# Second layer norm of a vision block: centring by one fp32 product a span instead of two F32R products of high and low parts

**Profile.** One profiled execution on the slowest core, in us unless ns is written; L12 is line 12 of the kernel. 1 busy time (PEld: TensorE's weight loads), 2 busy tenths in 40 slices (PEclk: granted clock), 3 DMA queues, 4 the chain that ended last, 5 costly groups with the idle time before them and its releaser, 6 DMA issues. The chain is left out here.

```text
span 1001.4 us, 24488 instructions
## 1 busy us (share of the span) xinstructions
PE 923.8 (92%) x6928; PEld 837.8 (84%) x6928; DVE 679.2 (68%) x2493; ACT 648.4 (65%) x2228; POOL 651.0 (65%) x660
## 2 busy tenths in 40 slices
PE   5999969999999999999969965999998998999997
PEld 4888848999999999999959824898998988989987
DVE  1555557777777777777744486778676775777766
ACT  1333349999988999989944342575665765756655
POOL 1444448778888778887755265677685775766665
PEclk9999979999999999999987965999999999999999
DMA  9777224343333344333311002232332322323322
GB/s 338 251 237 242 95 75 142 109 128 133 118 109 109 112 130 135 112 109 109 109 57 79 1 13 76 98 126 99 129 128 93 122 108 97 127 101 125 128 101 93
DMA packets 30634, 120.21 MB, mean 120 GB/s; under 512 B 3578, under 2 KB 15098, under 8 KB 26106
## 3 DMA queue, kind: packets, MB, share of 16 engines
q1 hardware_dynamic: 28440, 113.05, 32.8%
q10 hardware_dynamic: 2018, 5.13, 1.3%
HBM read 112.56 MB, written 5.60 MB: 118 GB/s over the span
## 5 line engine op out<-in xcount | busy, mean ns | idle before, releaser
L1245 POOL TENSOR_TENSOR hidden_lo<-hidden,hidden_hi 128x384 fp32r<-128x384 f32 x216 | 239.1, 1107 | 115.7 <-ACT hidden_hi L1356 114.1
L753 ACT ACTIVATE probs<-probs,neg_max 128x144 f32<-128x144 f32 x576 | 230.9, 405 | 3.0 <-DVE neg_max L849 2.8
L1414 DVE TENSOR_TENSOR silu<-silu,gates 128x384 f32<-128x384 f32 x192 | 127.5, 664 | 90.9 <-ACT silu L1342 59.1
L1342 ACT ACTIVATE silu<-g_ps 128x384 f32<-128x384 f32 x216 | 105.3, 487 | 83.7 <-PE g_ps L1284 82.0
L1356 ACT ACTIVATE hidden_hi<-hidden 128x384 fp32r<-128x384 f32 x216 | 113.3, 524 | 62.3 <-DVE hidden L1385 55.3
L655 PEld LDWEIGHTS attn_ps<-k_sb,y 128*128 128x128 f32 x1024 | 136.5, 191 | 6.6
L655 PE MATMUL attn_ps<-k_sb,y 128*128 128x144 f32 x1024 | 141.8, 287 | 0.0
L589 POOL TENSOR_TENSOR probs<-probs,inv_sum 128x1152 f32<-128x1152 f32 x64 | 135.3, 2114 | 0.0
L849 DVE CUSTOM_DVE_ANT_0 probs<-attn_ps,bias 128x144 f32<-128x144 f32 x512 | 126.6, 299 | 9.0 <-PE attn_ps L655 6.9
L1385 DVE TENSOR_TENSOR hidden<-silu,u_ps 128x384 f32<-128x384 f32 x216 | 119.5, 553 | 14.4 <-PE u_ps L1284 2.6
L753 ACT ACTIVATION_READ_ACCUMULATOR probs<-probs,neg_max 128x1 f32 x576 | 110.3, 192 | 0.0
(11 more groups left out here) (177 smaller groups left out, 2142.2 us busy)
## 6 DMA issues: line engine op xcount, KB each, us to landing
bias<-cb_dram SPq DMA_DIRECT2D x32, 1152.0 KB
gates<-gates_dram SPq DMA_DIRECT2D x48, 768.0 KB, 4.0
patches<-xp SPq DMA_DIRECT2D x32, 858.0 KB, 4.5
bias_rest<-cb_dram SPq DMA_DIRECT2D x64, 72.0 KB
out<-resid ACTq DMA_DIRECT2D x6, 768.0 KB, 3.7
gu_raw<-egu_t SPq DMA_DIRECT2D x1, 2176.0 KB, 8.2
down_raw<-ed_t SPq DMA_DIRECT2D x1, 1088.0 KB, 10.4
cb_dram<-cb_sb SPq DMA_DIRECT2D x64, 4.5 KB
```

The source lines that it names most:

```text
L753: a = act.activation(probs[:, par, m, t, :], probs[:, par, m, t, :], ACT.Exp, bias=neg_max[:, par, m, t:t + 1], scale=-1.0, accum_out=row_ ...
L1245: pool.tensor_tensor(hidden_lo[:, s, :], hidden[:, s % 2, :], hidden_hi[:, s, :].bitcast(F32), ALU.subtract).then_inc(hidden_split, 1)
L1414: dve.tensor_tensor(silu[:, s % 2, :], silu[:, s % 2, :], gates[:, bass.ds(b + s * XC, XC)], ALU.mult).then_inc(gates_free if last else ga ...
```

**Timings so far.**

- median of 3 runs: 1003.63 us (1001.11 to 1007.79)
- profiled execution, its own time: 1003.2 us
- its span: 1001.4 us
- PE busy: 923.8 us (92%), 6928 matmul records
- DVE busy: 679.2 us (68%)
- ACT busy: 648.4 us (65%)
- POOL busy: 651.0 us (65%)
- granted TensorE clock, mean: 0.96

**Computes.**

```python
def _layernorm(x, axis=-1, eps=1e-05):
    m = jnp.mean(x, axis=axis, keepdims=True)
    v = jnp.var(x, axis=axis, keepdims=True)
    return (x - m) / jnp.sqrt(v + eps)

def reference(x, ...):
    h = _L0_tok_ref(x, L0_tok_W, L0_tok_b, L0_tok_cls_token, L0_tok_pos_emb)
    h = h + _L0_attn_ref(_layernorm(h, axis=-1), L0_attn_Wq, ...)
    h = h + _L0_ffn_ref(_layernorm(h, axis=-1), L0_ffn_gate_w, ...)
    return h
```

**Change tried.**

`x_hi`, `x_lo` and the semaphores around them go, with VectorE's `high_parts` and GpSimd's whole block. TensorE reads the span straight from `resid` as fp32 and takes `centre` with its type read as fp32, in one product. The loop over the middle steps is written out.

```diff
-        x_hi, x_lo = sb("x_hi", [D, N, TC], F32R), sb("x_lo", [D, N, TC], F32R)
...
         def steps(eng, step):
-            for i in range(2):
-                step(i, i, False)
-            with eng.Fori(1, STEPS // 2 - 1) as i:
-                step(i * 2, 0, False)
-                step(i * 2 + 1, 1, False)
-            for i in range(STEPS - 2, STEPS):
+            for i in range(STEPS):
                 step(i, i % 2, i == STEPS - 1)
 
         @block.tensor
         def _(pe):
             def centring(i, k):
-                pe.wait_ge(x_split, i * N + k + 1)
                 after(pe, squared, (i - 1) * N + k + 1)
-                pe.matmul(cen_ps[:, k, :], centre[:, :], x_hi[:, k, :], start=True, stop=False)
-                pe.matmul(cen_ps[:, k, :], centre[:, :], x_lo[:, k, :], start=False, stop=True).then_inc(centred, 1)
+                pe.matmul(cen_ps[:, k, :], centre[:, :].bitcast(F32), resid[:, bass.ds(i * (N * TC) + k * TC, TC)],
+                          start=True, stop=True).then_inc(centred, 1)
...
-        @block.gpsimd
-        def _(pool):
-            def low_parts(i):
-                for k in range(N):
-                    pool.wait_ge(x_high, i * N + k + 1)
-                    pool.tensor_tensor(x_lo[:, k, :], resid[:, bass.ds(i * (N * TC) + k * TC, TC)],
-                                       x_hi[:, k, :].bitcast(F32), ALU.subtract).then_inc(x_split, 1)
-
-            low_parts(0)
-            with pool.Fori(1, STEPS) as i:
-                low_parts(i)
-
         @block.vector
         def _(dve):
-            def high_parts(i):
-                for k in range(N):
-                    after(dve, centred, (i - 1) * N + k + 1)
-                    dve.tensor_scalar(x_hi[:, k, :], resid[:, bass.ds(i * (N * TC) + k * TC, TC)], 1.0, None,
-                                      ALU.mult).then_inc(x_high, 1)
-
...
-                if not isinstance(i, int) or i < STEPS - 2:
-                    high_parts(i + 2)
...
             dve.memset(inv[:, Q:128], 0.0)
-            high_parts(0)
-            high_parts(1)
             steps(dve, step)
```

More of the change, by code:

```diff
@@ L75, in norm_stage @@
         turn_ps = ctx.enter_context(nc.psum_tensor(f"{name}_turn_ps", [128, 512], F32))
-        x_high, x_split, centred, squared = sem("x_high"), sem("x_split"), sem("centred"), sem("squared")
+        centred, squared = sem("centred"), sem("squared")
         var_ready, std_ready, inv_ready = sem("var_ready"), sem("std_ready"), sem("inv_ready")
```

**Effect.** The kernel now needs 0.8% more time.

The changed kernel takes 1013.61 us (median, 1009.15 to 1017.2); the kernel before, timed beside it, 1005.18 us (1001.11 to 1008.64). The ratio is 1.008, 95% interval 1.0066 to 1.0094: slower by 0.8%, some 8.4 us. The forecast was 1007 us, 1003 to 1011. The profiled execution took 1013.8 us, its span is 1012.0 us, and TensorE's mean granted clock is 0.956.

What follows compares the result with a forecast made beforehand. TensorE was taken to set the norm stage's pace. Terms of -0.5, +2.5, +4.2, 0 and 0 made +6 us; 2 to 3 us back for the clock left +3.5, hence 1007 us, 1003 to 1011 in 8 of 10 cases.

Steps and rivals of the forecast that it cites:

- all else keeps its instructions: Opening claim: the change acts only between 520.8 us and about 575 us, from attention's end to the gate stage's start.
- TensorE's price of the product: Norm stage: an fp32 product takes about 0.87 us, so a span costs about 0.4 us more at full clock.
- The start: Start of the norm stage: without the high and low parts TensorE begins 1.8 us earlier than at 522.69.
- the first three spans: Norm stage's opening spans: some 1.72 us each at half clock from 520.9, ending near 526.1, a change of -0.5 us.
- The clock: TensorE, busy without gaps from 520.9, gets the full clock earlier than 536 us, which takes 2 to 3 us back.
- step 0: First step of the norm stage, at a granted clock of 0.50: 3 spans at +0.85, +2.5 us.
- steps 1 to 4: Norm stage: 3 x 0.4 us less some 0.15 hidden in a wait, 1.05 us each, +4.2 us together.
- The last step: Last step of the norm stage: it centres nothing, so its change is 0.
- The rival that the clock would rise 6 us or more earlier: Norm stage: the earlier clock gives back all added work of steps 0 to 2, ending at 1002 us; no separate chance.
- The written out steps: Norm stage's middle steps without their loop: no loop gap is seen to be saved, 0.

**Why the prediction was wrong.**

**Where the time went.** The loss of 8.4 us has two parts of about the same size. Some 4 us stay when the code behind the norm stage is back in its place: with every queue of the changed kernel filled up to its former length the whole kernel is 3.9 us slower than before (1007.77 against 1003.83). With the routed experts left out of both kernels the change adds 4.0 us (674.79 to 678.81), though the code stands elsewhere there too, and in the profiles what is left of the feed-forward stage took 58.6 us instead of 56.5. That the first part lies in the norm stage is argued from the two profiles, 54.8 against 58.3 us there, and from TensorE's longer products. The other part, some 4 us (2 to 6 by the intervals), is made by the place of the code in the feed-forward stage, which the change doesn't touch. The changed kernel's programs are 27 words of 64 bytes shorter on TensorE, 30 on VectorE, 12 on ScalarE, 24 on GpSimd and 9 on SyncE, so all the code behind the norm stage stands elsewhere. Putting those words back, as waits that do nothing, took the ratio to the kernel before from 1.008 (1.0066 to 1.0094) to 1.0038 (1.0021 to 1.0055).

**The step that failed.** The prediction opened with "all else keeps its instructions" and took from it that all else keeps its time: its sum had terms for the norm stage alone, and nothing for the stages behind. In the two profiles the feed-forward stage went from 386.9 to 393.8 us with the same work. At a change of expert 24 us into it TensorE's idle time went from 0.93 to 3.29 us, with an instruction load going out as the gap began. Over the whole stage TensorE's own gaps grew by about 1 us (13.7 to 14.3), and its waiting for VectorE by 4.3 (2.5 to 6.8), behind long stops of VectorE at changes of expert that summed to 21.2 us instead of 6.9. The Trainium skill, Runtime: NRT & Kernel Launch, section Instruction fetch mechanics, says: "Branching breaks sequential prefetch." By that page a jump to code outside what the engine holds waits for its load; the trace agrees for TensorE, which stands still for about 3 us where the load goes out as the gap begins, and for 0.9 where it goes out as the gap ends. No row here shows a load behind VectorE's stops.

**TensorE's price of the product: right.** The forecast was 0.87 us for an fp32 product of 512 columns, 0.4 more than the F32R pair. At the full clock two of them take 1.80 us up to the start of the turn, against 1.01 for two pairs, and a step went from 7.04 to 8.04 us, +1.0, where 1.05 was forecast. The kernel before with its F32R pair issued twice, which gives TensorE the same four passes, lost 11.4 us (1.0113, interval 1.0084 to 1.0141), part of it perhaps again by a shifted program. The Trainium skill, FP8 and Floating Point Precision, section TensorE Precision Notes, has true fp32 as four passes through the array; the records agree: two a product, each as long as two F32R ones at their densest pace (0.43 to 0.45 against 0.23 us).

**The start: right in time, too small in the sum.** The rounding and the subtraction ahead of the first product were worth 1.85 us of start: TensorE began at 520.84 against 522.69, as forecast. But the sum took the first three spans at half clock and gained 0.5 us from them. In the profile they ran at the full clock, and the first variance products started 3.1 us earlier (523.49 against 526.58).

**The clock: missed, and the net figure is luck.** The forecast had the first steps at half clock, as before, with the full clock coming some microseconds earlier, worth 2 to 3 us; step 0 with the first spans was to change by -0.5 us in all. In the profile the stage ran at the full clock from its start, and that part became 6.5 us shorter (the second step's variance products start at 531.53 instead of 537.99). For steps 1 to 4 the forecast was +4.2 us; they took 37.26 us instead of 28.17, +9.1, as the clock fell to half in three of them, each 1.7 us longer (9.74 against 8.04). The last step, forecast at 0, took 10.4 instead of 9.4 us up to the end of its last `xn`, with a longer stretch at half clock. These sum to +3.5 for the norm stage with its 0.15 us later start, the forecast's figure, by misses that cancel. The rival that the clock would rise 6 us or more earlier and bring the time to 1002 us had its condition met here, but not its price, because of the later falls. One profile can't size the net either: the norm stage of the kernel before took 59.7 us in another execution (the one with the routed experts left out), and 59.8 with its loop written out and the same work, 5 us more than the 54.8 here, by the same kind of drops.

**The written out steps: forecast at 0, not needed for the loss.** The change with the loop kept lost as much as the whole change (1.0096, 1.0069 to 1.0123). The kernel before with only its loop written out took 1007.83 against 1004.41 us (1.0024, 1.0006 to 1.0042), a small loss that is clear of zero. It too moves the code behind it; whether that or the clock makes it wasn't tried.

**The base.** The forecast added 3.5 us to 1003.63, the median of three executions. With 20 executions the kernel before is at 1005.18, another 1.5 us. From there the forecast's sum gives 1008.7, and 4.9 us are missing.

**What stays open.** Which queue's shift makes the part in the feed-forward stage isn't settled. With TensorE's queue alone filled up the ratio was 1.0082 (1.0057 to 1.0107), with the other four alone 1.0057 (1.0038 to 1.0076). Only all five together gave 1.0038, and the first two intervals overlap both each other and that of the changed kernel. The profiles say which stops follow which programs. TensorE's long gap 24 us into the feed-forward stage is there in all three kernels that have the fp32 product and TensorE's program not filled up (3.29 us in the changed kernel, 3.18 with the loop kept, 3.57 with the other four filled), and about 1 us in all others. VectorE's long stops sum to 16.9 to 21.2 us in the three kernels that have the fp32 product and the other four programs not filled up (the changed one, the one with the loop kept, the one with TensorE's alone filled), and to 4.0 to 8.6 in all others. That the code's place makes some 4 us is shown by filling the queues; that it does so through instruction loads is shown at single gaps of TensorE and inferred for VectorE. Single profiles of the stage vary, though: with the other four queues filled it took 384.8 us, less than before. What makes the clock fall behind some runs of variance products and not behind others was not tried.

**What to carry to other kernels.**

A change in one stage moves the code of every stage behind it. Where such a stage jumps by data, compare its length in both profiles before putting a difference of half a per cent down to the edit, and time the edit with its queues filled up to their old length. Here one fp32 product of 512 columns cost 0.3 to 0.4 us more than the two F32R products at the full clock, in a stage where TensorE sets the pace. What the other engines were spared came back only where they had held TensorE up, 1.85 us at the stage's start.

**What was not expected of the hardware.**

- Instructions that do nothing made the kernel faster: 102 words more in the five queues, and the ratio fell from 1.008 to 1.0038.
- TensorE's idle time at one and the same jump was 3.29, 0.94, 0.81, 3.57 and 0.93 us, in the changed kernel, with all queues filled, with its own filled, with the other four filled, and in the kernel before.
- A stage whose TensorE queue never runs dry can still lose its full clock: at 534.5 the granted clock was 0.50 right behind 24 products of one column that had kept the engine busy for the whole of the window ahead (3.20 of 3.20 us), and the step was 1.7 us longer for it.
